# A second tile of 72, fetched row by row from ScalarE's queue

## The chip, the cores and the metric

One core of one Trainium2 chip runs the whole program. The metric is device time in microseconds, from the first to the last instruction of an execution with what lies around them; the median of several executions is compared.

## The reference: what is computed

A graph layer over 6250 nodes with 256 features and 106250 edges (self loops included), the edges sorted by their target node:

```python
h = relu(layernorm(x))
e = concat(h[src], h[dst]) @ W1 + b1                 # for every edge
mean_agg = segment_sum(e, dst) / max(deg, 1)
wn = w / (segment_sum(abs(w), dst) + 1e-8)[dst]      # w = eig[:, 0]
dir_av = segment_sum(e * abs(wn), dst)
dir_dx = abs(segment_sum(e * wn, dst) - h)
out = (concat(h, mean_agg, dir_av, dir_dx) @ W2 + b2) * snorm
out = x + h + relu(batchnorm(out))
```

Since the first product is linear, the kernel sums the rows h[src] for each target node first, in three weightings (1, |w|, w), and multiplies by W1 afterwards.

## The kernel before, in words

**Edges.** The 106250 edges are 831 tiles of 128. Four tiles make a group (`TILES`), six groups a period (`GROUPS`); there are 34 periods and a rest of four groups. A group's tiles lie in one of three buffers of `ring`, used in turn (`RING`).

**Gathers.** GpSimd fetches a tile with one indirect DMA (L599): 128 rows of `h_rows`, 1024 bytes each, one to a partition, by the indices in `idx`. It writes a group's buffer once TensorE has passed the group that had it three groups earlier (`passed`). The first 40 tiles are fetched from x itself, ahead of the loop, and normalised on the fly (`early`); 16 more go to spare buffers.

**A tile by hand.** In periods 5, 8, 11, ... 32 tile 1 of group 3 is left out of GpSimd's gathers. SyncE fetches it with 128 DMAs of one row each (`hand_rows`): it loads up to 16 indices into registers (L469), then issues a DMA per register (L472) into one of two buffers `hand`. The 128 rows are spread over three periods in parts of 43, 43 and 42, at group 2, behind SyncE's loads of the period: node rows (`load_rows`), and the first sums (`load_acc`), which wait for ScalarE's shift (`acc_shifted`).

**A group on the engines.** VectorE makes a selection matrix `sel` from the target nodes (L1085, L1088). TensorE multiplies it with the gathered rows (L691, `sum_group`): 64 sums by 256 features and a column of ones. ScalarE copies the result from PSUM to `grp` (L866, `group`), TensorE turns it (L701, L702, `turn_group`), and VectorE adds it to the window `acc` of the period's nodes (L1100). `grp` is single: the copy of group g waits until group g-1 is turned, and TensorE turns group g behind the sum of group g+1.

**A block of nodes.** Beside the six groups of period k runs the block of period k-1, cut into six parts, one behind each group (`part`, `product`): ScalarE's h_blk (L879, part 0), its shift of `acc` to the next window and b_rows (L885, L888, part 1), the dense products on TensorE (L708, L715), VectorE's scaling, and the absolute value on ScalarE (L893, part 5). TensorE's last product of the block, L715 by `product(GROUPS, ...)`, needs that absolute value. It stands behind the sum and the turn of group 0 of the following period; the transposes of the next node rows (L735) and the sum of group 1 come behind it.

Each engine runs its own instruction stream in program order; all of the order above is written out by hand. The edge loop is one function, `edge_loop`: five periods written out, a loop of three and one of one cycle pairs (six periods each), and the last periods written out.

Of the kernel before, what the change touches and what calls it, by code (L numbers as in the profile page):

```python
# [12 lines left out]
P = 128  # L13
# [19 lines left out]
HAND_REGS = 16  # L33
HAND_FIRST = 5
HAND_EVERY = 3
ADD_CYCLES = 3
HAND_PARTS = (0, 43, 86, P)
LEAD = 6
# [6 lines left out]
def build(nc, x, src, dst, eig, snorm, W1, b1, W2, b2, gamma, beta, out):  # L45
# [31 lines left out]
    with ctx:  # L77
        def sb(name, shape, dt=F32):
            return ctx.enter_context(nc.sbuf_tensor(name, shape, dt))

        def sem(name):
            return ctx.enter_context(nc.semaphore(name))

        def sems(name, n):
            return [sem(f"{name}{k}") for k in range(n)]
# [37 lines left out]
        bases = sb("bases", [1, units, UNIT_RUNS], I32)  # L123
        seg_at = sb("seg_at", [1, segs], I32)
        seg_gen = sb("seg_gen", [1, segs], I32)
        stats = sb("stats", [P, 2, SUPER, 6])
        early_stats = sb("early_stats", [P, 2, TILES, 6])
        mv = sb("mv", [P, chunks, 2])
        std = sb("std", [P, chunks])
        rstd = sb("rstd", [P, chunks])  # L130
# [16 lines left out]
        assert early_tiles == RING * TILES + 12 + 16  # L147
        hand = [thr[:, 0:D + 1].bitcast(F32), flat[:, 16 * (D + 1):17 * (D + 1)]]
        hand_idx = sb("hand_idx", [1, 2, P], I32)
        e_mv = sb("e_mv", [P, early_tiles, 2])  # L150
        e_std = sb("e_std", [P, early_tiles])
        e_rstd = sb("e_rstd", [P, early_tiles])
        e_shift = sb("e_shift", [P, early_tiles])

        def early(t):
            if t < RING * TILES:
# [81 lines left out]
        hand_ones = sem("hand_ones")  # L238
        hand_idx_loaded = sems("hand_idx_loaded", 2)
        hand_gathered = sems("hand_gathered", 2)  # L240
        sel_steps = sem("sel_steps")
        sel_ready = sem("sel_ready")
        passed = sem("passed")
# [49 lines left out]
        def known(number, *values):  # L293
            return isinstance(number, int) and number in values
# [20 lines left out]
        def from_pool(i, r, q):  # L315
            groups_in_period = q // RING + 1 - first_in_slot[q % RING] // RING
            if not (isinstance(i, int) and (HAND_FIRST + CYCLE * i + r) * GROUPS + q < spare_end):
                groups_in_period -= spare_in_slot[q % RING]
            tiles = (2 * TILES * CYCLE) * i + TILES * (2 * (HAND_FIRST + r) + groups_in_period)
            if known(HAND_FIRST + CYCLE * i + r, periods) and q == rest - 1:  # L320
                tiles = tiles - (slots - edge_tiles)
            if q % RING == HAND_Q % RING:
                done = sum(1 for at in (0, HAND_EVERY) if r > at or (r == at and q >= HAND_Q))
                if isinstance(i, int):
                    tiles = tiles - max(0, 2 * i + done)
                else:
                    tiles = (2 * TILES * CYCLE - 2) * i + (TILES * (2 * (HAND_FIRST + r) + groups_in_period) - done)
            return 16 * tiles

        def has_hand(k, q, r):  # L330
            return q == HAND_Q and r % HAND_EVERY == 0 and not (isinstance(k, int) and (k < HAND_FIRST or k >= hand_end))

        assert rest == 4

        def edge_loop(engine, group, part, last_slots=((0, 1), (), (), (2, 3, 4, 5))):
# [30 lines left out]
        def carry_waits(engine):  # L366
            engine.sem_inc(waits_carried, 1)
# [143 lines left out]
        def _(pool):  # L511
# [75 lines left out]
            def group(k, b, q, i, r, adds_residual):  # L587
                g = k * GROUPS + q
                if isinstance(g, int) and g < EARLY:
                    return  # L590
                if q == 0 or known(g, EARLY):
                    pool.wait_ge(idx_ready, k)
                pool.wait_ge(passed, free_after(g))
                carry_waits(pool)
                for t in range(TILES):
                    if has_hand(k, q, r) and t == HAND_T or isinstance(g, int) and g * TILES + t >= tiles:
                        continue
                    to = spare(g, t) if in_spare(g) else ring[:, q % RING * TILES + t, :]
# [9 lines left out]
        def _(pe):  # L608
# [51 lines left out]
            def sum_group(k, q, i, r):  # L660
                g = k * GROUPS + q
                if not known(g, 0, 1):
                    pe.wait_ge(grp_kept, g - 1)
                pe.wait_ge(sel_ready, g + 1)
                was_early = isinstance(g, int) and g < EARLY
                if was_early:
                    pe.wait_ge(early_ready, g + 1)
                    if g == RING:
                        pe.wait_ge(early_ones, 1)
                    if g == 2 * RING:  # L670
                        pe.wait_ge(early_ones, 2)
                elif in_spare(g):
                    pe.wait_ge(spare_gathered[g - spare_first], 16 * TILES)
                else:
                    pe.wait_ge(gathered[q % RING], from_pool(i, r, q))
                by_hand = has_hand(k, q, r)
                if by_hand:
                    buf, use = hand_use(i, r)
                    pe.wait_ge(hand_gathered[buf], 16 * P * use)
                for v in range(RUN_TILES):  # L680
                    for u in range(RUNS):
                        t = u * RUN_TILES + v
                        if was_early:
                            rows = early(g * TILES + t)
                        elif in_spare(g):
                            rows = spare(g, t)
                        elif by_hand and t == HAND_T:
                            rows = hand[buf]
                        else:
                            rows = ring[:, q % RING * TILES + t, :]  # L690
                        last = pe.matmul(group_ps[q % 2][u * COLS:(u + 1) * COLS, :], sel[:, q % 2, t, :],  # L691
                                         rows, start=(v == 0), stop=(v == RUN_TILES - 1), tile_position=(0, u * COLS), skip_group_check=True)
                last.then_inc(passed, 1)
# [108 lines left out]
        def _(act):  # L802
# [54 lines left out]
                        early_normal(g - 1)  # L857
            normal(supers)
            act.wait_ge(small_loaded, 64)

            def group(k, b, q, i, r, adds_residual):
                g = k * GROUPS + q
                act.wait_ge(passed, g + RING + 1)
                if not known(g, 0):
                    act.wait_ge(grp_turned, g)
                act.activation(grp[:, :], group_ps[q % 2], ACT.Copy).then_inc(grp_kept, 1)  # L866
                if isinstance(g, int) and g + LEAD - 1 < EARLY:
                    early_normal(g + LEAD - 1)
                    if g + LEAD < EARLY:
                        early_root(g + LEAD)  # L870
# [402 lines left out]
```

## Time and profile before

| | |
|---|---|
| median of 3 runs | 1117.65 us (1111.24, 1117.65, 1118.46) |
| the profiled execution's own time | 1112.57 us |
| its span, first to last instruction | 1110.6 us |
| GpSimd busy | 797.6 us, 72% |
| TensorE busy | 791.9 us, 71% |
| VectorE busy | 653.1 us, 59% |
| ScalarE busy | 264.1 us, 24% |

Busy time leaves out registers, branches, semaphores and the issue of DMAs: SyncE, which does nothing else, has no busy time at all, and a queue can be full while its engine's share is low. Times of the trace are counted from the span's start.

### The profile page before, as it was taken

How to read it: one execution, taken by the hardware profiler on the slowest of the kernel's cores; microseconds unless marked ns; L12 is line 12 of the kernel's file. 1: busy time of each engine (PE TensorE's matmuls, PEld its weight loads, DVE VectorE, ACT ScalarE, POOL GpSimd, SP SyncE). 2: the span in 40 equal slices, each digit the busy share in tenths (PEclk: the TensorE clock that was granted, in tenths of full speed). 3: DMA queues.
4: the chain of work that ended last, by engine and by line, in shares of the span. 5: the costliest groups of instructions: out<-in, count | busy, mean ns of one | idle time of the engine just before them, and what ended most of it. 6: DMA issues, size and time to landing. Idle time of an engine off the chain costs nothing.

```text
span 1110.6 us, 21032 instructions
## 1 busy us (share of the span) xinstructions
PE 791.9 (71%) x4997; PEld 618.5 (56%) x4997; DVE 653.1 (59%) x1786; ACT 264.1 (24%) x534; POOL 797.6 (72%) x844
## 2 busy tenths in 40 slices
PE   2058867777867777777777777676877767777776
PEld 1036656555655555665555556555656655656665
DVE  6967755556555565655565665555555456555575
ACT  5863212111111111111111111111111111211116
POOL 6767777777777777777777777777777777777710
PEclk9989999889899998988899998999899899988998
DMA  9966454544545554555554454445454554445405
GB/s 319 342 208 204 143 148 124 165 123 136 153 135 150 148 149 144 147 146 147 135 161 135 127 149 137 143 146 147 142 148 146 147 147 142 120 138 151 143 25 231
DMA packets 106644, 171.88 MB, mean 155 GB/s; under 512 B 17925, under 2 KB 76017, under 8 KB 106513
## 3 DMA queue, kind: packets, MB, share of 16 engines
q0 software_dynamic: 39408, 107.66, 33.4%
q1 hardware_dynamic: 66017, 62.76, 18.2%
q8 instruction: 47, 0.77, 0.3%
q14 instruction: 84, 0.69, 0.2%
q10 hardware_dynamic: 1088, 0.00, 0.1%
HBM read 156.72 MB, written 13.64 MB: 153 GB/s over the span
## 4 chain that ended last, share of the span: by engine, by line
POOL 41%; issue 26%; DMA 12%; PE 10%; DVE 4%; ACT 4%; SPq 1%; DVEq 0%; POOLq 0%; ACTq 0%
POOL ring L599 40%; DMA ring<-h_rows,idx 12%; PE bank L691 5%; PE bank L708 2%; PE bank L715 2%; ACT y_t L903 2%; POOL raw L599 1%; DMA xh<-in_x 1%; PE bank L701 1%; ACT y_t L817 1%; DVE early_stats L959 1%; PE bank L702 1%; ACT ring L838 1%; ACT acc L838 0%; DVE acc L1100 0%
## 5 line engine op out<-in xcount | busy, mean ns | idle before, releaser
L599 POOL DMA_INDIRECT ring<-h_rows,idx x765 | 738.1, 965 | 236.7 <-issue 227.5
L691 PE MATMUL bank<-ring,sel 128*64 128x257 f32 x1556 | 229.5, 413 | 261.9 <-DMA ring<-h_rows,idx 231.4
L1100 DVE TENSOR_TENSOR acc<-acc,bank 128x189 f32 x416 | 146.1, 351 | 305.7 <-PE bank L702 168.9
L691 PEld LDWEIGHTS bank<-ring,sel 128*64 128x64 f32 x1556 | 107.2, 142 | 333.8 <-issue 191.1
L866 ACT ACTIVATE grp<-bank 128x257 f32<-128x257 f32 x208 | 80.5, 387 | 761.8 <-PE bank L702 753.2
L708 PE MATMUL bank<-acc,w 128*128 128x182 f32 (+2 forms) x840 | 159.2, 346 | 0.0
L715 PE MATMUL bank<-acc,w 128*128 128x182 f32 (+2 forms) x840 | 152.4, 327 | 0.2 <-ACT acc L893 0.2
L708 PEld LDWEIGHTS bank<-acc,w 128*128 128x128 f32 x840 | 149.2, 216 | 0.0
L715 PEld LDWEIGHTS bank<-acc,w 128*128 128x128 f32 x840 | 134.6, 199 | 0.5 <-ACT acc L893 0.4
L701 PE MATMUL bank<-ident,grp 128*128 128x128 f32 x416 | 98.3, 321 | 11.6 <-DVE acc L1100 11.2
L1115 DVE TENSOR_TENSOR spread_b<-spread_b,bank 128x364 f32<-128x364 f32 (+2 forms) x105 | 55.2, 526 | 85.2 <-PE bank L708 79.7
L701 PEld LDWEIGHTS bank<-ident,grp 128*128 128x128 f32 x416 | 44.2, 149 | 100.9 <-issue 91.0
L702 PE MATMUL bank<-ident,grp 128*128 128x128 f32 x416 | 89.6, 301 | 0.0
L1155 DVE RECIPROCAL inv<-inv 128x364 f32<-128x364 f32 (+2 forms) x35 | 83.5, 2385 | 1.2
L1088 DVE TENSOR_TENSOR sel<-sel,edges_f 128x168 f32<-128x168 f32 x208 | 69.5, 334 | 20.3 <-DVE sel L1085 5.2
L702 PEld LDWEIGHTS bank<-ident,grp 128*128 128x128 f32 x416 | 71.0, 214 | 0.0
L885 ACT ACTIVATE acc<-acc 128x1926 f32<-128x1926 f32 x34 | 61.3, 1802 | 0.0
L1116 DVE TENSOR_TENSOR acc<-spread_b,inv 128x364 f32<-128x364 f32 (+2 forms) x105 | 56.1, 534 | 3.6
L708 PE MATMUL bank<-h_blk,w 128*128 128x182 f32 (+2 forms) x280 | 57.6, 356 | 0.6 <-ACT h_blk L879 0.6
L1112 DVE TENSOR_TENSOR spread_b<-b_rows,acc 128x364 f32<-128x364 f32 (+2 forms) x105 | 55.2, 526 | 0.6 <-ACT b_rows L888 0.4
L708 PEld LDWEIGHTS bank<-h_blk,w 128*128 128x128 f32 x280 | 52.1, 225 | 0.7 <-ACT h_blk L879 0.7
L1085 DVE TENSOR_TENSOR sel<-nodes_iota,edges_f 128x84 f32<-128x84 f32 x208 | 50.7, 244 | 0.6 <-issue 0.6
(103 smaller groups left out, 579.4 us busy)
## 6 DMA issues: line engine op xcount, KB each, us to landing
acc<-first_sums SPq DMA_DIRECT2D x34, 819.0 KB
ring<-h_rows,idx POOLq DMA_INDIRECT x765
raw<-h_rows SPq DMA_DIRECT2D x640, 1.0 KB
thr<-h_rows SPq DMA_DIRECT2D x640, 1.0 KB
xh<-in_x SPq DMA_DIRECT2D x12, 512.0 KB, 10.7
h_rows<-y_t SPq DMA_DIRECT2D x12, 512.0 KB
h_rows_sb<-h_rows SPq DMA_DIRECT2D x33, 182.0 KB
out<-xh SPq DMA_DIRECT2D x11, 512.0 KB
```

What stands on the lines that cost most here:

```text
L599: pool.indirect_dma_start(out=to[:, 0:D], out_offset=None, in_=h_dram, in_offset=bass.IndirectOffsetOnAxis(ap=idx[:, b, q * TILES + t:q * ...
L691: last = pe.matmul(group_ps[q % 2][u * COLS:(u + 1) * COLS, :], sel[:, q % 2, t, :], rows, start=(v == 0), stop=(v == RUN_TILES - 1), tile ...
L701: pe.transpose(to[:, h * P:(h + 1) * P], grp[:, h * P:(h + 1) * P], ident[:, :])
L702: pe.matmul(to[:, HALVES * P:PARTS * P], grp[:, D:D + 1].to_broadcast([P, P]), ident[:, :], start=True, stop=True, skip_group_check=True). ...
L708: last = pe.matmul(to[:, ho, 0:w], weights[:, c * HALVES + h, ho * P:(ho + 1) * P], of[:, h, :], start=(start and h == 0), stop=(stop and ...
L715: last = pe.matmul(out_ps[:, ho, 0:w], w2[:, c * HALVES + h, ho * P:(ho + 1) * P], of[:, h, :], start=(c == 0 and h == 0 and ho == 0), sto ...
L866: act.activation(grp[:, :], group_ps[q % 2], ACT.Copy).then_inc(grp_kept, 1)
L885: act.activation(acc[:, 1 - b, :, 0:AHEAD], acc[:, b, :, NB:W], ACT.Copy).then_inc(acc_shifted, 1)
L1088: dve.tensor_tensor(s[:, :, 1:SUMS, :], s[:, :, 0:1, :].to_broadcast([P, TILES, 2, WINDOW]), edges_f[:, ABS_W:W_ + 1, at].rearrange("p v t ...
L1100: dve.tensor_tensor(to, to, turned[:, :, u, 0:SEL].rearrange("p h (v n) -> p v h n", v=SUMS), ALU.add).then_inc(added, 1)
L1116: return dve.tensor_tensor(to, spread_b[:, :, 0:w], inverse_of.unsqueeze(1).to_broadcast([P, HALVES, w]), ALU.mult)
L1155: dve.reciprocal(inv[:, :, 0:w], inv[:, :, 0:w]).then_inc(rows_ready, 1)
```

## The change

A second tile is taken from GpSimd: tile 1 of group 5 (`ACT_Q`) in periods 7, 10, ... 31. ScalarE fetches it with 128 DMAs of one row each. The rows are dealt over the three periods up to its use by `ACT_ROWS`: 48, 48 and 32 rows, behind the copy of each group, and ahead of that group's part of the block. The registers are loaded at groups 0 and 3, each time for three groups. The index list is fetched by a DMA of ScalarE into unused columns of `thr` (from column 264). The rows go to one buffer, `act_hand`, the first columns of `norms`, a tensor that now holds the statistics of the layernorm, which are dead by then. TensorE's sum of that group waits for all 128 rows.

```diff
+ACT_Q = 5
+ACT_ROWS = ((4, 4, 11, 8, 11, 10), (4, 4, 11, 8, 11, 10), (4, 4, 12, 12, 0, 0))
...
-        stats = sb("stats", [P, 2, SUPER, 6])
-        early_stats = sb("early_stats", [P, 2, TILES, 6])
...
-        e_mv = sb("e_mv", [P, early_tiles, 2])
-        e_std = sb("e_std", [P, early_tiles])
-        e_rstd = sb("e_rstd", [P, early_tiles])
-        e_shift = sb("e_shift", [P, early_tiles])
+        norms = sb("norms", [P, 5 * early_tiles + 12 * TILES + 12 * SUPER])
...
+        act_hand = norms[:, 0:D + 1]
+        act_idx = thr[0:1, D + 8:D + 8 + P]
...
+        def has_act_hand(k, q, r):
+            return q == ACT_Q and r % HAND_EVERY == HAND_EVERY - 1 and not (isinstance(k, int) and (k < HAND_FIRST or k >= hand_end))
...
+                if known(g, spare_end):
+                    pool.memset(act_hand[:, D:D + 1], 1.0).then_inc(hand_ones, 1)
-                    if has_hand(k, q, r) and t == HAND_T or isinstance(g, int) and g * TILES + t >= tiles:
+                    if (has_hand(k, q, r) or has_act_hand(k, q, r)) and t == HAND_T or isinstance(g, int) and g * TILES + t >= tiles:
...
+                by_act = has_act_hand(k, q, r)
+                if by_act:
+                    pe.wait_ge(act_gathered, 16 * P * act_use(i, r))
+                if known(g, HAND_FIRST * GROUPS - 1):
+                    pe.wait_ge(hand_ones, 3)
...
+            def load_act_idx(k):
+                first = (k * (GROUPS * TILES) + (ACT_Q * TILES + HAND_T)) * P
+                act.dma_start(act_idx, src[bass.ds(first, P)].rearrange("(a e) -> a e", a=1)).then_inc(act_idx_loaded, 16)
+
+            def act_rows(k, q, i, r):
+                part = r % HAND_EVERY
...
+                    first = sum(map(sum, ACT_ROWS[0:part]))
+                    if part == 0 and q == 0:
+                        act.wait_ge(act_idx_loaded, 16 * act_use(i, r))
+                        carry_waits(act)
+                    since = q // RING * RING
+                    at = sum(ACT_ROWS[part][0:since])
+                    if q == since:
+                        n = sum(ACT_ROWS[part][q:q + RING])
+                        act.reg_load(act_regs[0:n], act_idx[0:1, first + at:first + at + n])
+                    done = sum(ACT_ROWS[part][0:q])
+                    for n in range(done, done + ACT_ROWS[part][q]):
+                        row = act.snap(act_regs[n - at], min_val=0, max_val=N - 1)
+                        act.dma_start(act_hand[first + n:first + n + 1, 0:D], h_dram[bass.ds(row, 1), :]
+                                      ).then_inc(act_gathered, 16)
+                    if part == HAND_EVERY - 1 and q == GROUPS - 1 and not (
+                            isinstance(k, int) and k + HAND_EVERY >= hand_end):
+                        load_act_idx(k + HAND_EVERY)
...
                 act.activation(grp[:, :], group_ps[q % 2], ACT.Copy).then_inc(grp_kept, 1)
+                if not known(k, periods):
+                    act_rows(k, q, i, r)
```

## Rows read from the trace of the kernel before

**Rows 1.** Page, part 1: busy time, share of the span, instructions.

```profile
PE 791.9 (71%) x4997; PEld 618.5 (56%) x4997; DVE 653.1 (59%) x1786; ACT 264.1 (24%) x534; POOL 797.6 (72%) x844
```

**Rows 2.** Groups by line: busy us, mean ns, idle before, releasers.

```profile
L599 POOL DMA_INDIRECT ring<-h_rows,idx x765 | 738.1, 965 | 236.7 <-issue 227.5 <-PE bank L691 9.1
L691 PE MATMUL bank<-ring,sel 128*64 128x257 f32 x1556 | 229.5, 413 | 261.9 <-DMA ring<-h_rows,idx 231.4 <-DVE sel L1088 30.3
```

**Rows 3.** Timeline of GpSimd: start, length, idle before. Two group starts.

```profile
518.80 0.95 POOL L599 DMA_INDIRECT ring<-h_rows,idx  x1 [0.30 <-issue]
520.05 0.95 POOL L599 DMA_INDIRECT ring<-h_rows,idx  x1 [0.30 <-issue]
...
530.18 0.95 POOL L599 DMA_INDIRECT ring<-h_rows,idx  x1 [0.30 <-issue]
```

**Rows 4.** Windows, L599 alone, periods 15 to 18: length, busy, count.

```profile
469.00:499.70 30.70, 23.40 (x24) 0.89 0.49 141
499.70:530.10 30.40, 23.09 (x24) 0.89 0.50 143
530.10:558.90 28.80, 21.80 (x23) 0.88 0.54 148
558.90:589.10 30.20, 22.88 (x24) 0.94 0.50 145
```

**Rows 5.** Timeline of SyncE's queue: 16 rows, and a part's 42.

```profile
520.78 6.53 SPq L472 DMA_DIRECT2D raw<-h_rows  x16
520.78 23.83 SPq L472 DMA_DIRECT2D raw<-h_rows  x42
```

**Rows 6.** Lines L472 and L469: ns min/median/max, first and last start.

```profile
L472 SPq DMA_DIRECT2D raw<-h_rows x640: 217/225/302, 107.4 to 905.2; - x160
...
L469 SPq TENSOR_LOAD <-hand_idx x1: 992/992/992, 192.2 to 192.2; - x1
...
L469 SPq TENSOR_LOAD <-hand_idx x1: 3322/3322/3322, 517.3 to 517.3; - x1
```

**Rows 7.** Line L1183, VectorE's register loads of six values.

```profile
L1183 DVEq TENSOR_LOAD <-bases x2: 808/1109/1410, 501.7 to 522.4; - x2
```

**Rows 8.** Timeline of ScalarE and TensorE, periods 15 to 17.

```profile
494.41 0.39 ACT L866 ACTIVATE grp<-bank 128x257 f32<-128x257 f32 x1 [4.54 <-PE bank L702]
...
501.33 1.09 PE L691 MATMUL bank<-ring,sel 128*64 128x257 f32 x8 [1.64 <-DMA ring<-h_rows,idx]
...
503.11 0.39 ACT L866 ACTIVATE grp<-bank 128x257 f32<-128x257 f32 x1 [4.17 <-PE bank L702]
503.39 0.50 ACT L893 ACTIVATE acc<-acc 128x364 f32<-128x364 f32 x1
...
508.77 2.13 PE L715 MATMUL bank<-acc,w 128*128 128x182 f32 x8
...
511.63 1.09 PE L691 MATMUL bank<-ring,sel 128*64 128x257 f32 x8 [0.41 <-DMA ring<-h_rows,idx]
...
525.49 0.39 ACT L866 ACTIVATE grp<-bank 128x257 f32<-128x257 f32 x1 [4.83 <-PE bank L702]
...
532.00 1.09 PE L691 MATMUL bank<-ring,sel 128*64 128x257 f32 x8 [1.24 <-DMA ring<-h_rows,idx]
...
552.63 0.65 PE L691 MATMUL bank<-ring,sel 128*64 128x257 f32 x4
```

**Rows 9.** DMA issues: count, median us from issue to landing.

```profile
raw<-h_rows,idx POOLq DMA_INDIRECT x16, 3.2
```

**Rows 10.** Waits of SyncE's queue between 300 and 1000 us.

```profile
SPq L367 <- ACT acc L885: 23.2, 9, 5.1
```

**Rows 11.** Timeline of the opening: ScalarE's and SyncE's queues.

```profile
1.87 0.49 ACTq L804 DMA_DIRECT2D small<-in_L_gnn_gamma  x1
...
1.72 0.26 SPq L385 DMA_DIRECT2D raw<-in_src  x1
```

More of the change, by code:

```diff
@@ L149, in build @@
         hand_idx = sb("hand_idx", [1, 2, P], I32)
-        e_mv = sb("e_mv", [P, early_tiles, 2])
-        e_std = sb("e_std", [P, early_tiles])
-        e_rstd = sb("e_rstd", [P, early_tiles])
-        e_shift = sb("e_shift", [P, early_tiles])
+        norms = sb("norms", [P, 5 * early_tiles + 12 * TILES + 12 * SUPER])
+        e_mv = norms[:, 0:2 * early_tiles].rearrange("p (t k) -> p t k", k=2)
+        e_std, e_rstd, e_shift = [norms[:, k * early_tiles:(k + 1) * early_tiles] for k in (2, 3, 4)]
+        early_stats = norms[:, 5 * early_tiles:5 * early_tiles + 12 * TILES].rearrange("p (u t k) -> p u t k", u=2, k=6)
+        stats = norms[:, 5 * early_tiles + 12 * TILES:].rearrange("p (u t k) -> p u t k", u=2, k=6)
+        act_hand = norms[:, 0:D + 1]
+        act_idx = thr[0:1, D + 8:D + 8 + P]
         def early(t):
@@ L240, in build @@
         hand_gathered = sems("hand_gathered", 2)
+        act_idx_loaded = sem("act_idx_loaded")
+        act_gathered = sem("act_gathered")
         sel_steps = sem("sel_steps")
@@ L321, in from_pool @@
                 tiles = tiles - (slots - edge_tiles)
-            if q % RING == HAND_Q % RING:
-                done = sum(1 for at in (0, HAND_EVERY) if r > at or (r == at and q >= HAND_Q))
+            by_hand_in_slot = {HAND_Q % RING: ((0, HAND_EVERY), HAND_Q), ACT_Q % RING: ((HAND_EVERY - 1, CYCLE - 1), ACT_Q)}
+            if q % RING in by_hand_in_slot:
+                uses, at_q = by_hand_in_slot[q % RING]
+                done = sum(1 for at in uses if r > at or (r == at and q >= at_q))
                 if isinstance(i, int):
@@ L331, in has_hand, with act_use @@
             return q == HAND_Q and r % HAND_EVERY == 0 and not (isinstance(k, int) and (k < HAND_FIRST or k >= hand_end))
+        def has_act_hand(k, q, r):
+            return q == ACT_Q and r % HAND_EVERY == HAND_EVERY - 1 and not (isinstance(k, int) and (k < HAND_FIRST or k >= hand_end))
+        def act_use(i, r):
+            return 2 * i + r // HAND_EVERY + 1
+        assert sum(map(sum, ACT_ROWS)) == P and ACT_Q % RING != HAND_Q % RING and hand_end <= periods
         assert rest == 4
@@ L688, in sum_group @@
                             rows = hand[buf]
+                        elif by_act and t == HAND_T:
+                            rows = act_hand
                         else:
@@ L859, in _ @@
             act.wait_ge(small_loaded, 64)
+            act.wait_ge(hand_ones, 2)
+            act_regs = [act.alloc_register(f"row{n}") for n in range(max(sum(part[q:q + RING]) for part in ACT_ROWS for q in range(0, GROUPS, RING)))]
+            def load_act_idx(k):
[3 more added lines that the diff above has]
+                part = r % HAND_EVERY
+                if not (isinstance(k, int) and not HAND_FIRST <= k + HAND_EVERY - 1 - part < hand_end) and not (
+                        isinstance(k, int) and k < HAND_FIRST):
+                    first = sum(map(sum, ACT_ROWS[0:part]))
[15 more added lines that the diff above has]
+                        load_act_idx(k + HAND_EVERY)
+            load_act_idx(HAND_FIRST + HAND_EVERY - 1)
             def group(k, b, q, i, r, adds_residual):
```

## The prediction

> **What bounds the kernel now.** I read the busy shares first: no engine passes 72%, GpSimd is at 797.6 us and ScalarE only at 24% [rows 1]. So the shares alone name no bound. The costliest groups do: the 765 gathers of L599 take 965 ns each, and nearly all the idle time ahead of them, 227.5 us, is "issue", time in which GpSimd waited for nothing the profile shows; 9.1 us are put down to TensorE [rows 2]. The timeline of GpSimd says the same in single steps: a gather every 1.25 us, of which 0.30 us is issue, group after group without a break [rows 3]. TensorE's sums (L691) in contrast wait 231.4 us for those gathers to land [rows 2]. From the first edge period to the last the time is the number of gathers times their spacing.
>
> The kernel has already made the experiment once. One tile in 72 is fetched by SyncE, so every third period holds 23 gathers and not 24. The neighbouring periods took 30.70, 30.40 and 30.20 us, the short one 28.80 [rows 4]. Mean 30.43, so one gather less shortened its period by 1.6 us in this stretch; the busy time and the issue of one gather, 965 ns and 227.5/735 ns, make 1.27 us [rows 2], the bare spacing 1.25 us [rows 3]. I take 1.26.
>
> **What the change removes.** The new tile is tile 1 of group 5 in the last period of each cycle of three, from period 7 to 31: nine gathers. 9 x 1.26 = 11.3 us. They lie on the path that sets the end, as long as nothing else comes late there. How late may something be? GpSimd refills a buffer of the ring three groups after its last use. The sum at 511.63 us, 1.09 us long, frees the buffer of the group whose first gather starts at 520.05 [rows 3, 8]: 7.3 us of slack. That slack is what has to hide everything below.
>
> **What it adds: 128 rows in a cycle on ScalarE's queue.** The trace of before has no such row there. SyncE's are the nearest: 16 rows in 6.53 us, so (6.53 - 0.23) / 15 = 0.42 us a row, of which the DMA instruction is 225 ns [rows 5, 6]. ScalarE's only DMAs, with 256 elements and not one, take 0.49 us [rows 11]; with that in place of 0.225 a row would be 0.69 us. Below 0.42 I see no reason. I take 0.42, since SyncE's row has the same shape, one element of 1024 bytes.
>
> The register loads have two prices. Sixteen values take 992 ns when the list starts at value 0, but 3322 ns when it starts at value 86 [rows 6]; six values on VectorE take 808 or 1410 ns, alternating between a start that is a multiple of four values and one that is not [rows 7]. So a start off a multiple of four costs 3322/16 = 0.21 us a value. The six new lists of a cycle start at 0, 19, 48, 67, 96 and 116 of an array that itself starts at column 264. Those at 19 and 67, with 29 values each, are slow: 6.0 us each. The other four (19, 19, 20 and 12 values) I put at 1.2 us each, by 992 ns for 16.
>
> A period of the first two kinds then adds 48 x 0.42 + 6.0 + 1.2 = 27.4 us to a ScalarE queue, of the third kind 32 x 0.42 + 2.4 = 15.8 us. ScalarE's own work is 24% of 30.4 us, 7.3 us [rows 1], and most of it runs beside the row instructions, which are not the engine's. The first kind thus fills its period nearly to the brim, and the third gives room back. On average it fits; what matters is the order inside the period.
>
> **Who waits behind the rows.** I lay the second period's rows into the trace's period that begins at 469.0. The copy of group 3 stands at 494.41 [rows 8]. Behind it come the slow load and 8 rows: 6.0 + 3.4, so the copy of group 4 goes out at 503.8. TensorE wants it after the sum of group 5, which starts at 501.33 and ends 502.4 [rows 8]: 1.4 us late. Eleven rows, 4.6 us: the copy of group 5 at 508.4, not 503.11. Ten rows, 4.2 us: the absolute value (L893) that follows in program order starts at 512.6 and not at 503.39, done at 513.1 [rows 8]. That is the costly one. TensorE's product with it (L715) stood at 508.77 and now starts at 513.1, 4.3 us late, and the transposes of node rows and the sum of the next period's group 1 stand behind it in TensorE's queue [rows 8]. That sum, at 511.63 before, starts about 515.8 and ends at 516.9. GpSimd needs it at 520.05 [rows 3]: 3.1 us are left of 7.3. So on this path the edit costs nothing, but it eats more than half of the cover.
>
> The lateness doesn't pile up: groups 0 and 1 carry four rows each, 1.7 us against 5 us of gathers, and ScalarE is on time again by the copy of group 2. The shift of the sums (L885) in group 1 goes out some 5 us late, and SyncE's load of the next sums waits for it, see the second rival.
>
> **The rows themselves.** The last 12 rows of a tile go out behind the copy of group 3 of the third period, at 525.49 before: 1.2 + 5.0 us makes 531.7 [rows 8]. A landing after a row's issue the trace does not show; a gather into the same kind of buffer lands 3.2 us after its issue [rows 9], and I bound a row's by 1 and 4 us. The sum that uses them starts at 532.00 [rows 8], with one gather less at 530.7. So TensorE waits to 532.7 or 535.7, 2 to 5 us, in one group of 18. Its own buffer is wanted again two groups into the next period, at about 539 (530.18, plus two groups of 5 us, less 1.25) [rows 3]: hidden, with at least 2 us over.
>
> **Moved at no cost:** the statistics' buffers become views of one tensor, with the same instructions; GpSimd gets one memset of a single column, once; the index list's load has a whole group to land. **Sum:** -11.3 us. The profiled execution took 1112.57 us around a span of 1110.6, which gives 1101.3; the median of the three runs is 5.1 us higher, and from it the sum gives 1106.3. I forecast 1106.
>
> **Rivals.** *ScalarE's queue becomes the bound (slower).* The 3.1 us left are shared by the 8 + 11 + 10 = 29 rows ahead of the absolute value: 0.107 us a row. From 0.53 us a row on, GpSimd stands still for the ring in each of the 18 periods of the first two kinds: 29 x 0.01 x 18 = 5.2 us for every further 0.01 us. At 0.57 us that is 21 us, less the 11.3 saved: 1127. At 0.69 the cycle's queue alone is 128 x 0.69 + 16.8 = 105 us against some 90 now, and the kernel would lose over 100 us. For it speaks ScalarE's 0.49 us for a DMA [rows 11]; against it that these DMAs have 256 elements. 15%.
>
> *SyncE falls behind.* Its queue is nearly full: between 300 and 1000 us it waited 23.2 us for the shift [rows 10], 3.0 us in a cycle of 90. The cycle shrinks by 1.26, so 1.7 us are left for 128 rows, 0.013 us a row. A SyncE DMA of one element took 0.26 us in the opening while ScalarE issued its own, against 0.225 in the loop [rows 6, 11]. If every row paid that 0.035 us, SyncE would lack 4.5 - 1.7 = 2.8 us a cycle, 25 us in nine. Some 10 us of that are absorbed: its rows end at 520.78 + 23.83 = 544.6 for a sum at 552.63, 8.0 us less a landing of 3.2, and GpSimd wants that sum's buffer only in the period that begins at 558.90, 5.2 us after the sum's end, taken at 1.1 us [rows 4, 5, 8, 9]. Left is a loss of 15 us against the gain of 11.3: 1121. If the two queues overlap half of the time, SyncE lacks 0.5 us a cycle, 5 us in nine, and nothing is lost; so this gives 1106 to 1121, in the middle 1113. 18%.
> On this bears a rule of the Trainium skill (Perfetto Trace Analysis, "DMA Instruction — HWDGE (DVE, Sync)"): the block that writes descriptors is shared by the issuing queues and locked for one at a time. By it two queues at 225 ns each would alternate at 450 ns, near the full 0.035 us above, and the time would be 1121. The opening speaks against a lock over the whole instruction, since both queues' DMAs ran side by side there.
>
> *The gain is lost in part to late rows:* landings of 6 us and more, or late SyncE rows and a late absolute value meeting in one group. GpSimd then waits 0.5 us or so in each of 18 periods: 1115. 7%.
>
> **How the numbers follow.** Forecast 60%, the others 15, 18 and 7. The highest saving that the traces allow is the nine gathers, so nothing lies far below the forecast but the spread of the runs (1111.24 to 1118.46 before): low 1098. The high end takes in the second and third rival: 1121; outside stays the first rival and a little of the rest. A measurement of this kernel tells about 1% from no change, and 11.3 of 1117.65 is 1.01%: the forecast itself is split between "faster by over 1%" and "within 1%". Faster 0.35, same 0.50, slower 0.15.
>
> **What would show it.** GpSimd: 756 gathers in L599's ring group, spacing still 1.25 us, short periods twice in three. ScalarE's rows at 0.42 us; two loads of 6 us a cycle; the absolute value 9 us later in two periods of three, and TensorE waiting for it. SyncE's rows still 0.42 us apart. I am wrong if GpSimd's gathers show waits for TensorE beyond 0.3 us, if rows take over 0.5 us on ScalarE, or if SyncE's loads of sums fall behind from cycle to cycle.

## The result, and the profile after

| | median us | runs | ratio to before |
|---|---|---|---|
| before | 1115.88 | 4, 1111.24 to 1118.46 | |
| after | 1178.08 | 4, 1173.87 to 1179.70 | 1.0565 [1.0538, 1.0593] |

The change is 5.7% slower, where 1106 was forecast and 1121 was the end of the range. The profiled execution of the changed kernel has a span of 1174.4 us, 63.8 more than before. Line numbers moved: L615 is the gather (L599 before), L714 the sum (L691), L724 the turn (L701), L738 the last product (L715), L919 the copy (L866), L934 h_blk (L879), L940 the shift (L885), L948 the absolute value (L893), L1155 VectorE's add (L1100), L486 SyncE's rows (L472), L381 its loads of sums (L367). L902 and L906 are ScalarE's new register loads and rows.

Busy time of after first, then, in a fence of its own, the groups of gathers, sums and turns (columns as in [rows 1] and [rows 2]):

```profile
PE 823.9 (70%) x4997; PEld 631.9 (54%) x4997; DVE 650.9 (55%) x1786; ACT 265.9 (23%) x534; POOL 788.9 (67%) x836
```

```profile
L615 POOL DMA_INDIRECT ring<-h_rows,idx x756 | 729.0, 964 | 310.0 <-issue 221.9 <-PE bank L714 86.9 <-DVE idx L1133 1.2
L714 PE MATMUL bank<-ring,sel 128*64 128x257 f32 x1538 | 241.1, 432 | 90.0 <-DMA ring<-h_rows,idx 32.5 <-DMA norms<-h_rows 31.8 <-DVE sel L1143 24.0
...
L724 PE MATMUL bank<-ident,grp 128*128 128x128 f32 x416 | 98.7, 322 | 147.7 <-ACT grp L919 75.1 <-DVE acc L1155 72.2
```

Nine gathers are gone and each still takes 964 ns; issue fell from 227.5 to 221.9 us. That is the gain, and it is there. But GpSimd now waits 86.9 us for TensorE to free the ring, where it was 9.1 [rows 2]; TensorE in turn waits only 32.5 us for gathers, where it was 231.4 [rows 2], and 147.7 us at its turns, for ScalarE's copy and for VectorE's add. The bound has changed hands. ScalarE's busy share did not show it: 24% before, 23% after.

The chain of work that ended last says who has it (first line by engine, second by line):

```profile
ACTq 34%; PE 22%; issue 13%; ACT 10%; DVE 6%; POOL 6%; DMA 5%; DVEq 3%; SPq 1%; POOLq 0%
ACTq L906 20%; ACTq L902 11%; PE bank L714 6%; PE bank L738 6%; POOL ring L615 5%; ACT acc L940 4%; PE bank L724 3%; PE bank L731 3%; ACTq L905 3%; DMA norms<-h_rows 2%; DMA ring<-h_rows,idx 2%; PE bank L725 2%; DVEq L1238 2%; DVE acc L1155 2%; ACT y_t L958 1%
```

ScalarE's queue holds a third of it, the rows 20% and the 54 register loads alone 11%. The price of each (ns, minimum, median and maximum):

```profile
L902 ACTq TENSOR_LOAD <-thr x54: 952/1864/6540, 180.0 to 1045.3; - x54
...
L906 ACTq DMA_DIRECT2D norms<-h_rows x1152: 228/228/978, 182.0 to 1051.3; - x192
```

The periods 14 to 17, by the windows of L615 (length, busy, count). Counted from period 5 in the order of `ACT_ROWS`, these four are of the first, second, third and first kind; in before they took 29.0 (by the trace), 30.70, 30.40 and 28.80 [rows 4]:

```profile
461.50:492.40 30.90, 22.56 (x23) 0.89 0.48 135
492.40:527.00 34.60, 22.90 (x25) 0.85 0.45 133
527.00:560.00 33.00, 21.89 (x23) 0.90 0.44 124
560.00:590.80 30.80, 21.89 (x24) 0.94 0.42 118
```

Now the steps. The timeline of ScalarE, TensorE, VectorE and GpSimd in after, from one copy of group 3 to the next (the slow load itself, 526.68 to 533.05, falls between the first two lines):

```profile
526.67 0.39 ACT L919 ACTIVATE grp<-bank 128x257 f32<-128x257 f32 x1 [4.31 <-PE bank L725]
...
533.21 3.49 ACTq L906 DMA_DIRECT2D norms<-h_rows  x8
...
536.87 0.39 ACT L919 ACTIVATE grp<-bank 128x257 f32<-128x257 f32 x1 [9.81 <-issue]
537.02 4.15 ACTq L906 DMA_DIRECT2D norms<-h_rows  x11
...
537.39 0.69 PE L724 MATMUL bank<-ident,grp 128*128 128x128 f32 x2 [4.42 <-ACT grp L919]
...
541.34 0.39 ACT L919 ACTIVATE grp<-bank 128x257 f32<-128x257 f32 x1 [4.08 <-issue]
541.49 3.75 ACTq L906 DMA_DIRECT2D norms<-h_rows  x10
...
545.29 0.51 ACT L948 ACTIVATE acc<-acc 128x364 f32<-128x364 f32 x1 [3.56 <-issue]
...
545.85 1.58 PE L738 MATMUL bank<-acc,w 128*128 128x182 f32 x8 [3.34 <-ACT acc L948]
...
547.97 1.98 PE L714 MATMUL bank<-ring,sel 128*64 128x257 f32 x8
...
550.77 0.94 POOL L615 DMA_INDIRECT ring<-h_rows,idx  x1 [3.55 <-PE bank L714]
...
552.59 1.81 ACT L940 ACTIVATE acc<-acc 128x1926 f32<-128x1926 f32 x1 [1.33 <-issue]
...
554.64 0.84 DVE L1155 TENSOR_TENSOR acc<-acc,bank 128x189 f32 x2 [2.71 <-ACT acc L940]
...
555.05 0.44 PE L724 MATMUL bank<-ident,grp 128*128 128x128 f32 x2 [1.95 <-DVE acc L1155]
...
555.55 2.63 PE L731 MATMUL bank<-acc,w 128*128 128x182 f32 x16
555.75 0.39 ACT L919 ACTIVATE grp<-bank 128x257 f32<-128x257 f32 x1 [0.74 <-PE bank L725]
...
558.11 1.09 PE L714 MATMUL bank<-ring,sel 128*64 128x257 f32 x8
...
561.08 0.39 ACT L919 ACTIVATE grp<-bank 128x257 f32<-128x257 f32 x1 [4.94 <-PE bank L725]
```

Read it as a ring. The copy of group 3 is followed by the slow load and eight rows, these by the copy of group 4, eleven rows, the copy of group 5, ten rows and the absolute value; TensorE's product waits 3.34 us for that, and the sum of the next period's group 1 comes behind. So far the forecast had it. But then the shift, late too, holds VectorE's add by 2.71 us, the add holds TensorE's turn by 1.95 us, the copy of group 2 comes behind that turn, and the next copy of group 3 behind that. From copy to copy it takes 561.08 - 526.67 = 34.4 us. The gathers of a period take 30.4 [rows 4]. A ring of 34.4 us that closes on itself is paid in every such period, whatever cover there was at the start. This period is no exception: by the trace the median of nine is 34.6 us from a copy of group 3 in the first kind to the next, 34.4 us in the second and 28.5 us in the third.

### The profile page after: what moved, and what is told of

Same layout as the page of the kernel before. It is cut to its first block, busy times and chain, and to the rows that moved or that the text cites. A ratio compares the mean times of both kernels' runs of the same rounds, so it can differ in the third digit from the quotient of the medians.

```text
span 1174.4 us, 24582 instructions
## 1 busy us (share of the span) xinstructions
PE 823.9 (70%) x4997; PEld 631.9 (54%) x4997; DVE 650.9 (55%) x1786; ACT 265.9 (23%) x534; POOL 788.9 (67%) x836
## 3 DMA queue, kind: packets, MB, share of 16 engines
q0 software_dynamic: 38976, 106.48, 31.2%
## 4 chain that ended last, share of the span: by engine, by line
ACTq 34%; PE 22%; issue 13%; ACT 10%; DVE 6%; POOL 6%; DMA 5%; DVEq 3%; SPq 1%; POOLq 0%
ACTq L906 20%; ACTq L902 11%; PE bank L714 6%; PE bank L738 6%; POOL ring L615 5%; ACT acc L940 4%; PE bank L724 3%; PE bank L731 3%; ACTq L905 3%; DMA norms<-h_rows 2%; DMA ring<-h_rows,idx 2%; PE bank L725 2%; DVEq L1238 2%; DVE acc L1155 2%; ACT y_t L958 1%
## 5 line engine op out<-in xcount | busy, mean ns | idle before, releaser
L615 POOL DMA_INDIRECT ring<-h_rows,idx x756 | 729.0, 964 | 310.0 <-issue 221.9
L1155 DVE TENSOR_TENSOR acc<-acc,bank 128x189 f32 x416 | 145.7, 350 | 360.0 <-PE bank L725 215.4
L714 PE MATMUL bank<-ring,sel 128*64 128x257 f32 x1538 | 241.1, 432 | 90.0 <-DMA ring<-h_rows,idx 32.5
L919 ACT ACTIVATE grp<-bank 128x257 f32<-128x257 f32 x208 | 80.0, 384 | 674.1 <-PE bank L725 371.2
L738 PE MATMUL bank<-acc,w 128*128 128x182 f32 (+2 forms) x840 | 187.1, 378 | 55.2 <-ACT acc L948 55.2
L724 PE MATMUL bank<-ident,grp 128*128 128x128 f32 x416 | 98.7, 322 | 147.7 <-ACT grp L919 75.1
L714 PEld LDWEIGHTS bank<-ring,sel 128*64 128x64 f32 x1538 | 106.6, 149 | 166.3 <-issue 111.8
L738 PEld LDWEIGHTS bank<-acc,w 128*128 128x128 f32 x840 | 163.7, 234 | 59.0 <-ACT acc L948 58.9
L724 PEld LDWEIGHTS bank<-ident,grp 128*128 128x128 f32 x416 | 45.0, 152 | 243.8 <-issue 153.7
L731 PE MATMUL bank<-acc,w 128*128 128x182 f32 (+2 forms) x840 | 147.3, 328 | 0.0
L731 PEld LDWEIGHTS bank<-acc,w 128*128 128x128 f32 x840 | 135.9, 200 | 0.0
L940 ACT ACTIVATE acc<-acc 128x1926 f32<-128x1926 f32 x34 | 61.5, 1808 | 33.6 <-issue 33.6
L1182 DVE SCALAR_TENSOR_TENSOR y_t<-bank,small,sn 128x182 f32 (+3 forms) x70 | 24.9, 398 | 71.1 <-PE bank L738 70.6
L731 PE MATMUL bank<-h_blk,w 128*128 128x182 f32 (+2 forms) x280 | 50.7, 324 | 13.4 <-ACT h_blk L934 13.4
L731 PEld LDWEIGHTS bank<-h_blk,w 128*128 128x128 f32 x280 | 43.8, 194 | 15.3 <-ACT h_blk L934 15.3
```

The costliest lines, as they stand in the source:

```text
L615: pool.indirect_dma_start(out=to[:, 0:D], out_offset=None, in_=h_dram, in_offset=bass.IndirectOffsetOnAxis(ap=idx[:, b, q * TILES + t:q * ...
L724: pe.transpose(to[:, h * P:(h + 1) * P], grp[:, h * P:(h + 1) * P], ident[:, :])
L731: last = pe.matmul(to[:, ho, 0:w], weights[:, c * HALVES + h, ho * P:(ho + 1) * P], of[:, h, :], start=(start and h == 0), stop=(stop and ...
L738: last = pe.matmul(out_ps[:, ho, 0:w], w2[:, c * HALVES + h, ho * P:(ho + 1) * P], of[:, h, :], start=(c == 0 and h == 0 and ho == 0), sto ...
L940: act.activation(acc[:, 1 - b, :, 0:AHEAD], acc[:, b, :, NB:W], ACT.Copy).then_inc(acc_shifted, 1)
L1155: dve.tensor_tensor(to, to, turned[:, :, u, 0:SEL].rearrange("p h (v n) -> p v h n", v=SUMS), ALU.add).then_inc(added, 1)
```

## The experiments

Two theories at the start. **The closed chain:** what counts is how long ScalarE's queue holds the copies behind the slow list and the rows; each period with such a list costs what the ring is longer than the gathers, about 4 us. **Rivals:** late rows at group 5 of the third kind of period (31.8 us in the wait of L714 above); carried lateness that the ring of buffers absorbs once; SyncE; or something that only the slow kind of load does to others. In the expectations theory A is the closed chain, B a queue of which only the volume counts, and C late rows or a slower SyncE. "Per cycle" below is three periods, from the first gather of period 5 to that of period 32 by the trace, divided by nine: 97.0 us in after.

**Lists that start at a multiple of four.** In each of the first two kinds one row moves from group 4 to group 2; no list starts off a multiple of four any more, and the lengths 19 and 29 become 20 and 28.

```diff
-ACT_ROWS = ((4, 4, 11, 8, 11, 10), (4, 4, 11, 8, 11, 10), (4, 4, 12, 12, 0, 0))
+ACT_ROWS = ((4, 4, 12, 8, 10, 10), (4, 4, 12, 8, 10, 10), (4, 4, 12, 12, 0, 0))
```

> One row moves from group 4 to group 2 in the first two periods of a cycle, so that every register list starts at a multiple of four values; 128 rows as before. Theory A (a closed chain: ScalarE's copies, absolute value and shift stand in one chain with TensorE and VectorE from a copy of group 3 to the next, and what stands ahead of a link is added to it and carried on): the slow load of 6.4 us becomes some 1.6, 4.8 us less in 18 periods, more than the 4.1 us a period by which the changed kernel lies above the forecast, (1178 - 1105)/18; so 1105 to 1120. Theory B (a full queue: only the volume of ScalarE's loads and rows counts): the same 4.8 us less of volume, 1105 to 1120. Theory C (rows land late at nine sums, or SyncE's rows are slowed by ScalarE's): the load is none of its causes, 1165 to 1178.

Measured 1106.18 us, ratio 0.990 [0.9852, 0.9947]: the whole loss is gone, and the forecast's 1106 is there. The line of the loads says what was changed; the longest of 54 is 2.0 us, not 6.5. By the trace the list of 28 takes 1.90 us (median) where that of 29 took 6.40, and the list of 20 at group 0 takes 1.44 where that of 19, from the same start, took 1.87:

```profile
L902 ACTq TENSOR_LOAD <-thr x54: 957/1438/2002, 180.7 to 970.2; - x54
```

GpSimd's wait for TensorE falls from 86.9 to 16.7 us. The late rows still make TensorE wait, 18.6 us in seven times, and cost nothing that shows.

**The block's part ahead of the rows.** The slow lists stay; behind each copy ScalarE does h_blk, shift or absolute value first and the rows afterwards.

```diff
-                if not known(k, periods):
-                    act_rows(k, q, i, r)
+                slot[0] = (k, q, i, r)
...
+            def part_then_rows(p, j, b):
+                part(p, j, b)
+                k, q, i, r = slot[0]
+                if not known(k, periods) and not known(j, periods):
+                    assert p == q
+                    act_rows(k, q, i, r)
...
-            edge_loop(act, group, part, ((0,), (1,), (), (5,)))
+            edge_loop(act, group, part_then_rows, ((0,), (1,), (), (5,)))
```

> In every group ScalarE's part of the block (h_blk, shift and b_rows, absolute value) goes ahead of the group's rows instead of behind them; the same loads, the slow ones too, and the same rows. Theory A: the absolute value comes 3.9 us earlier and the shift 1.7 us, 5.6 us off the chain in 18 periods, against 4.1 to be had: 1105 to 1125. Theory B: the volume is the same, 1170 to 1180. Theory C: 1170 to 1180.

Measured 1138.67 us, ratio 1.0162 [1.0098, 1.0225], between the expectations: 93.0 us per cycle, so half of the loss. Loads and rows are the same as in after and some 40 us are gone: theory B, by which only the volume counts, is refuted. The absolute value and the shift no longer stand behind rows, but the copies do. Four waits of this kernel (line waited for: us in total, times, longest):

```profile
PE bank L724 <- DVE acc L1162: 102.9, 56, 3.6
...
PE bank L724 <- ACT grp L920: 85.4, 36, 4.5
...
PE bank L714 <- DMA ring<-h_rows,idx: 28.9, 18, 2.5
...
PE bank L714 <- DMA norms<-h_rows: 28.1, 9, 4.0
```

At its turns TensorE waits for the copies and for the add no less than in after (75.1 and 72.2 us), and little for gathers. By the trace the sum of the next period's group 1 now ends 18.8 us after the copy of group 3 (median of the first kind; 23.9 in after, 17.4 in before), but from copy to copy it still takes 32.4 us. I read it so: the parts behind the rows make one half of the chain's excess, the copies of groups 4 and 5 the other. The 28.1 us for late rows stay a rival for the rest.

**Both.** The aligned lists and the part first, the two diffs above together.

> The lists of the first kernel and the order of the second. Theory A: the chain is some 10 us shorter than in the changed kernel, well under the gathers' 30 us; the nine gathers are then gained in full, 1104 to 1107. Theory B: as with the lists alone, 1105 to 1120. Theory C: 1165 to 1178.

Measured 1105.93 us, ratio 0.9897 [0.9849, 0.9946], the same as aligned lists alone. With quick lists the order inside ScalarE's queue is worth nothing that shows.

**No rows at all.** The nine tiles are left out: nobody fetches them, and TensorE sums what lies in the ring's buffer.

```diff
-                    pe.wait_ge(act_gathered, 16 * P * act_use(i, r))
+                    pass
...
-                            rows = act_hand
+                            rows = ring[:, q % RING * TILES + t, :]
...
-            load_act_idx(HAND_FIRST + HAND_EVERY - 1)
...
-                if not known(k, periods):
-                    act_rows(k, q, i, r)
```

> The nine tiles are left out of GpSimd's gathers and fetched by nobody: no loads and no rows on ScalarE, no wait for them; TensorE sums what the ring's buffer held before, so nine tiles of edges are wrong. It measures the term that was to be gained. Theories A, B and C: nine gathers of 1.26 us, 11.3 us, ratio to the kernel before 0.990. If the gathers' spacing isn't what sets the end: ratio 0.995 to 1.0.

Measured 1104.44 us, ratio 0.9889 [0.9846, 0.9932]: nine gathers are worth 1.1%, 12 us where 11.3 were worked out. The aligned kernel, in the same comparison, lies 1.7 us above, within the spread of both. So 1152 rows on ScalarE's queue are as good as free once the lists are quick.

**One slow list a cycle.** Aligned lists in the first kind of period, the slow one in the second only.

```diff
-ACT_ROWS = ((4, 4, 11, 8, 11, 10), (4, 4, 11, 8, 11, 10), (4, 4, 12, 12, 0, 0))
+ACT_ROWS = ((4, 4, 12, 8, 10, 10), (4, 4, 11, 8, 11, 10), (4, 4, 12, 12, 0, 0))
```

> Fast lists in the first period of a cycle, the slow list of 29 values at group 3 only in the second; 128 rows. Carried lateness (theory A: a slow period ends some 4 us late, the ring covers that once, and the next periods with a shorter chain take it back): nearly nothing is lost, 1105 to 1112. Each slow period costs its own 4 us whatever stands before it: half of the loss of the changed kernel, 1135 to 1147.

Measured 1137.92 us, ratio 1.0181 [1.0132, 1.0230]; 92.9 us per cycle, 3.7 above the aligned 89.2, where two slow lists cost 7.8. Each slow list pays for itself. Two quick periods between two slow ones give almost nothing back, so that cover which absorbs the lateness once and is then given back is refuted; the expectation had counted that to theory A, and this part of the theory fell. From copy to copy, by the trace, the quick first kind takes 30.2 us here and the slow second kind 34.9.

**The quick load doubled.** Meant to stretch the list without making it slow.

```diff
-                        act.reg_load(act_regs[0:n], act_idx[0:1, first + at:first + at + n])
+                        for _ in range(2 if since else 1):
+                            act.reg_load(act_regs[0:n], act_idx[0:1, first + at:first + at + n])
```

> The kernel with all lists fast, with the load at group 3 issued twice over: 2.0 us more behind the copy of group 3 in every period, a dose between 2.0 and 6.4 us. Theory A: the chain of a period is 34.4 us with the load of 6.4, so 32.0 with 4.0, against 30 of the gathers and in part taken back in the third period: 1115 to 1140. Theory B (volume): ScalarE's queue gets 4.9 us in a cycle, less than half of the 9 that the slow lists add, 1106 to 1125. If only a slow load itself (not its length) does harm: 1106.

Measured 1107.39 us, ratio 0.9921 [0.9894, 0.9947]. The trace has 54 loads and not 81, of the same lengths:

```profile
L903 ACTq TENSOR_LOAD <-thr x54: 956/1438/1934, 179.9 to 970.5; - x54
```

The second load of the same registers is not among the executed instructions. The run repeats the aligned kernel and says nothing of the dose.

**SyncE's lists aligned too.** Both edits of "Both", and SyncE's parts begin at multiples of four.

```diff
-HAND_PARTS = (0, 43, 86, P)
+HAND_PARTS = (0, 44, 88, P)
```

> Fast lists and parts ahead of rows, and SyncE's rows too in parts of 44, 44 and 40 whose lists start at multiples of four: its loads shrink by some 11 us in a cycle. Theory A and B: SyncE isn't late, no change against the same kernel with SyncE's old lists, 1104 to 1107. If SyncE's full queue holds the kernel back (the second rival): 1098 to 1103.

Measured 1103.37 us, ratio 0.9890 [0.9843, 0.9937]: the fastest of the study, between the two forecasts, but its ratio is that of "Both" (0.9897). What it does to SyncE is plain; its waits for the shift between 300 and 1000 us, with columns as in [rows 10]:

```profile
SPq L381 <- ACT acc L940: 76.1, 23, 5.1
```

In "Both" it is 13.9 us. SyncE gets some 60 us of room and the time stays: SyncE is not the bound. The trace of this fastest kernel has one row more that matters, TensorE's waits for late rows:

```profile
PE bank L714 <- DMA norms<-h_rows: 27.1, 9, 4.0
```

That is nearly after's 31.8 us in nine times, and here it costs nothing that shows. The wait for late rows is hidden as long as the rest of the ring has room.

**The gathers kept.** The changed kernel, with all rows issued and waited for, but GpSimd gathers the nine tiles as well and TensorE sums those.

```diff
...
-                    if (has_hand(k, q, r) or has_act_hand(k, q, r)) and t == HAND_T or isinstance(g, int) and g * TILES + t >= tiles:
+                    if has_hand(k, q, r) and t == HAND_T or isinstance(g, int) and g * TILES + t >= tiles:
...
-                            rows = act_hand
+                            rows = ring[:, q % RING * TILES + t, :]
```

> The changed kernel, slow lists and all, except that GpSimd gathers the nine tiles as before and TensorE sums those; ScalarE still loads and issues all rows and TensorE still waits for them, but their data aren't used. Theory A: the end is set by the chain on ScalarE, TensorE and VectorE and not by the gathers, so nine gathers more cost little: 1174 to 1184. If the gathers still set the pace between the delays, they come on top: 1187 to 1192.

Measured 1174.29 us, ratio 1.0510 [1.0452, 1.0567]. Nine gathers more, and no more time than after. In the changed kernel the gathers no longer set the end.

**Seven short loads, and nine.** What is still open is whether the slow list hurts by its length or by its kind. The aligned kernel, with the 28 values of group 3 loaded in pieces, every one into registers of its own: seven of four values, or eight of two and one of twelve.

```diff
-                        act.reg_load(act_regs[0:n], act_idx[0:1, first + at:first + at + n])
+                        cuts = list(range(0, 29, 4)) if n == 28 else [0, n]
+                        for lo, hi in zip(cuts, cuts[1:]):
+                            act.reg_load(act_regs[lo:hi], act_idx[0:1, first + at + lo:first + at + hi])
```

(for the other one `list(range(0, 17, 2)) + [28]`)

> The aligned kernel, but at group 3 of the first two kinds of period the 28 values are loaded in seven pieces of four, each from a multiple of four values. If a piece takes about 0.5 us, as single short loads do in the trace, the seven take some 3.5 us in place of 2.0, between the quick list and the slow one of 6.4. Theory of the closed chain (34.4 us from the copy of group 3 to the next with the slow load, against 30.4 us of gathers, so 30.0 with the quick one): the chain becomes 31.5 us, 1.1 us too long in 18 periods, 20 us: 1118 to 1132. Rival, that only the slow kind of load does harm (it may hold something that other queues need): as aligned, 1104 to 1110. Second rival, that any lateness is carried until the ring is empty, by all or nothing: 1165 to 1180.

> The aligned kernel, but the 28 values are loaded as eight pieces of two and one of twelve, all quick kinds. Estimated by single short loads in the trace, eight times about 0.6 and 1.0: some 6 us, the length of the slow list. If the length alone counts, the chain is some 34 us and the time 1160 to 1180, as with the slow list. If only the slow kind of load does harm: 1104 to 1110.

The loads by line, first of the kernel with pieces of four, then with pieces of two:

```profile
L904 ACTq TENSOR_LOAD <-thr x162: 306/313/1480, 178.0 to 973.3; - x162
```

```profile
L904 ACTq TENSOR_LOAD <-thr x198: 481/500/1456, 178.8 to 1010.8; - x198
```

Four values from a multiple of four take 0.31 us, two take 0.50. The loads between the copy of group 3 and its first row, from the start of the first load to the end of the last (median of the 18 periods, by the trace):

| at group 3 | loads, us | median us | ratio to before | per cycle, us |
|---|---|---|---|---|
| one of 28 values, aligned | 1.90 | 1106.18 | 0.9900 [0.9852, 0.9947] | 89.2 |
| seven of 4 | 2.52 | 1111.95 | 0.9961 [0.9930, 0.9992] | 89.6 |
| eight of 2, one of 12 | 5.13 | 1142.77 | 1.0259 [1.0230, 1.0288] | 93.3 |
| one of 29, off a multiple of four | 6.40 | 1178.08 | 1.0565 [1.0538, 1.0593] | 97.0 |

From 2.52 to 6.40 us a cycle grows by 7.4 us, with two such lists in it: 3.7 us a list for 3.88 us of length, or 4.3 with the one row more, 0.39 us, that after has behind this copy. The steps are not even: from 2.52 to 5.13 us a list costs 1.9 us for 2.6, from there to the slow list 1.9 for 1.7 (row included). So, as an estimate from these four kernels, the first 3 us or so are covered, and a microsecond beyond them costs about a microsecond. Both pieces came out shorter than I had taken them (3.5 and 6 us), so both times lie below my expectation; the seven of four, at 1111.95 us, lie nearer to the rival's 1104 to 1110.

"Only the slow kind does harm" isn't refuted by the pieces of two alone: they have a ratio of 1.026 against the aligned 0.990, but at 0.25 us a value they are priced like the slow list (0.22), and not like the aligned one (0.07). Against it stand two other runs: with the part first the slow lists are the same and half of the loss is gone, and in the next run the time grows in a period that has no slow list.

**The last rows earlier.** The changed kernel with its slow lists, and the third kind of period dealt the other way.

```diff
-ACT_ROWS = ((4, 4, 11, 8, 11, 10), (4, 4, 11, 8, 11, 10), (4, 4, 12, 12, 0, 0))
+ACT_ROWS = ((4, 4, 11, 8, 11, 10), (4, 4, 11, 8, 11, 10), (12, 12, 4, 4, 0, 0))
```

> The changed kernel with its slow lists, but the 32 rows of the third kind of period are dealt 12, 12, 4, 4 and not 4, 4, 12, 12, so the last rows go out some 3 us or more earlier ahead of the sum that uses them. In the changed kernel TensorE waits 31.8 us in nine times for late rows. If that wait sets part of the time: 1146 to 1165. If the chain of the first two kinds of period does it: no change, 1168 to 1185.

Measured 1207.45 us, ratio 1.0844 [1.0818, 1.0869], slower than either theory had it. TensorE's waits for late rows are gone from the trace, and the time rose by 29 us. By the trace the first two kinds of period became shorter (mean 30.3 and 33.4 us in after, 29.6 and 31.2 here) and the third longer (33.3 and 39.9). ScalarE at the start of a third kind of period shows why:

```profile
552.67 0.51 ACT L948 ACTIVATE acc<-acc 128x364 f32<-128x364 f32 x1 [3.56 <-issue]
...
554.93 4.78 ACTq L906 DMA_DIRECT2D norms<-h_rows  x12
559.83 0.47 ACT L934 ACTIVATE h_blk<-bank 128x364 f32<-128x364 f32 x1 [6.38 <-issue]
...
560.82 4.15 ACTq L906 DMA_DIRECT2D norms<-h_rows  x11
```

Twelve rows now stand ahead of h_blk, and twelve more ahead of the shift, in a queue that is late from the period before. I had counted on room there; the ring closes through groups 0 and 1 too. All the lists in this period are quick (28 values, 1.91 us at group 0, where 20 took 1.44), so what it loses it loses almost wholly to rows, by their place in the queue.

**The part first and the last rows earlier.** This tells what is left of the loss with the part first: the second and the last diff together.

> The block's part ahead of the rows, slow lists kept, and the rows of the third kind dealt 12, 12, 4, 4. With the part first alone the time was 1138.7, and TensorE waited 28.1 us in nine times for late rows. If those waits are what is left of the loss: 1105 to 1118. If it is the copies of groups 4 and 5, still 6 to 8 us late behind the slow list: 1130 to 1145.

Measured 1149.09 us, ratio 1.0321 [1.0297, 1.0345], 10 us above the part first alone. TensorE no longer waits for late rows, and for the copies it still waits 69.1 us in 34 times. That is nearer to the second expectation, but it isn't clean: the first two kinds of period are 1.5 us shorter together than with the part first alone, and the third, with 24 rows dealt to its groups 0 and 1, 2.4 us longer. So this run moves lateness rather than removes it. That late rows alone cost nothing that shows stands on the fastest kernel above.

## Why the prediction was wrong

**Right, by size.** The gain: -11.3 us forecast, 12 measured (the rows left out; by the trace a cycle takes 90.2 us in before and 88.9 without them). The row on ScalarE: 0.42 us forecast. Ten rows in 3.75 us make (3.75 - 0.23) / 9 = 0.39; the bound of 0.69 did not come. The slow load: 6.0 forecast, 6.40 measured. Not so the other lists, put at 1.2 us each: by the trace they took 1.87 and 1.86 (19 values), 1.44 (20) and 0.96 (12). The late rows: "2 to 5 us, in one group of 18 ... hidden", with 3.5 us a time in after (31.8 / 9) and no cost that shows when the lists are quick.

**Right, within one period.** From the copy of group 3 on I had the copy of group 4 after 9.4 us, that of group 5 after 14.0, the absolute value after 18.2 and the end of the sum of group 1 after 22.5. The trace has 10.2, 14.7, 18.6 and 23.3.

**The failed step: "The lateness doesn't pile up: ... ScalarE is on time again by the copy of group 2"**, and with it "3.1 us are left of 7.3. So on this path the edit costs nothing". I saw that the shift goes out late and followed it to SyncE's loads only. VectorE's add (L1155) waits for it as well, TensorE's turn for the add, and the copy of group 2 for the turn. In before the add followed the shift at once:

```profile
515.67 0.84 DVE L1100 TENSOR_TENSOR acc<-acc,bank 128x189 f32 x2 [0.27 <-ACT acc L885]
...
520.27 0.39 ACT L866 ACTIVATE grp<-bank 128x257 f32<-128x257 f32 x1 [4.24 <-PE bank L702]
```

There the copy of group 2 comes 520.27 - 494.41 = 25.9 us after that of group 3; in after 555.75 - 526.67 = 29.1. It was 3.2 us late where I had it on time, and so was all that follows. By the trace's medians over the nine periods of this kind it is 23.8 and 29.1 us, so more than 3.2. Nor is the queue free from there on: the 11 or 12 rows behind the copy of group 2, which I didn't count there, end only 0.2 to 0.4 us ahead of the copy of group 3 in periods 8 to 15.

The next period then starts its slow list late, with the cover partly spent. In after GpSimd's ring slack, from the end of the sum that frees a buffer to the first gather into it, is 5.5 us at the least in the first period with rows and 0.8 us by group 4 of the second, where GpSimd waits for the sum. From there each slow list is paid. The cover was also taken from one group: in before that slack is 3.4 to 7.7 us over the loop, median 6.7, and 7.3 is near its upper end. My 7.3 us were a store that is emptied once; what comes back to it in every period is only what the ring of waits is shorter than the gathers. With the quick lists the measured doses put that at some 1 us, as an estimate: the list grew by 4.5 us, the row that the aligned lists move makes it 4.9, and the period, (97.0 - 89.2) / 2, grew by 3.9.

**The rivals.** "ScalarE's queue becomes the bound" is what happened, but the point from which I let it decide (0.53 us a row) and its price (1127) were wrong: it decides at 0.39 us a row, through the slow list, and costs 62 us. "SyncE falls behind" fell: it waits 52.7 us for the shift between 300 and 1000 us, against 23.2 [rows 10], so it is early; and giving it room changed nothing. The rule of the Trainium skill that I weighed there (Perfetto Trace Analysis, "DMA Instruction — HWDGE (DVE, Sync)") is not borne out as a price: beside ScalarE's 228 ns per row, SyncE's DMA instructions keep their median of 225 ns, as in [rows 6]. By the trace 612 of SyncE's 1280 rows ran while one of ScalarE's did, and their median is 225 ns too.

```profile
L486 SPq DMA_DIRECT2D raw<-h_rows x640: 217/225/438, 106.7 to 972.3; - x160
```

**What stays open.** TensorE's mean granted clock is 0.904 in after and 0.929 in before. The mean alone doesn't set the time: at 0.917 the profiled execution with pieces of two has a span of 1140.9 us, at 0.918 the one with SyncE's lists aligned 1100.2. How much it adds to the chain's length, and how far it follows from TensorE's waiting, no run here separates.

## What to carry to other kernels

An in-order queue that has work for others behind its own is a latency, not a share: lay its added instructions along the whole loop of waits until that loop comes back to itself, and compare the lap with the period of the bound. Slack in a ring of buffers pays for lateness once; lateness that comes in every period needs room in every period. And where a list is read into registers, let each piece start at a multiple of four values and hold a multiple of four: one row moved from group 4 to group 2 in two lists separates 5.7% slower from 1% faster here.

## What the runs showed of the hardware

Loading registers took 0.31 us for four values from a multiple of four and 1.90 us for 28 (0.27 for each four). Started off a multiple of four, 29 values took 6.40 us, 0.22 a value. Values that don't fill a four are dear too: from the same start 19 took 1.87 us and 20 only 1.44, and two took about 0.50 us whether they start at a multiple of four or not. A load that is repeated into the same registers is not among the executed instructions (54 loads, not 81). And a row fetched with an index from a register cost ScalarE's queue 0.39 us, beside 0.42 us on SyncE's, with both of them at it.
